# One row maximum over 1024 scores and one fused finish of the attention output

## The diff under test

The row maximum of a tile whose two halves need no mask was taken as two maxima of 512 columns and their minimum after negation; it is now one maximum of 1024 columns, behind a wait for both halves. The tiles with a masked half keep their instructions. The finish of a query tile, a multiplication by the inverse denominator and an addition of the reloaded input, is now one instruction, which waits for the input. The tile hm is gone.

```diff
+        p.wait("vector", T, t_qk)
         p.wait("vector", SC, sc_prev_parity)
         p.wait("vector", GP, lb_gp[rr])
         p.wait("vector", GP, nm_gp[t])
-        if len(halves) == 2 and not masked[0] and not masked[1]:
-            p.wait("vector", T, t_qk - 1)
-            p.emit("vector", lambda e, j=j, rr=rr: e.reduce_max(
-                hm[:, rr:rr + 1], sp[j][:, 0:512], axis=AX.X, negate=True), inc=V)
-            p.wait("vector", T, t_qk)
-            p.emit("vector", lambda e, j=j, rr=rr: e.reduce_max(
-                lb[:, rr:rr + 1], sp[j][:, 512:1024], axis=AX.X, negate=True), inc=V)
-            p.emit("vector", lambda e, rr=rr: e.tensor_tensor(
-                out=lb[:, rr:rr + 1], in0=lb[:, rr:rr + 1], in1=hm[:, rr:rr + 1],
-                op=ALU.min), inc=V)
-        else:
-            ...
+        for h in halves:
+            if masked[h]:
+                ...
+        p.emit("vector", lambda e, j=j, rr=rr, ncol=ncol: e.reduce_max(
+            lb[:, rr:rr + 1], sp[j][:, 0:ncol], axis=AX.X, negate=True), inc=V)
...
-            p.emit("vector", lambda e, r=rr_: e.tensor_scalar(
-                out=O[r][:], in0=O[r][:], scalar1=invl[:, r % 2:r % 2 + 1],
-                scalar2=None, op0=ALU.mult), inc=V)
             p.wait("vector", LDX[2], ldv)
-            p.emit("vector", lambda e, r=rr_: e.tensor_tensor(
-                out=O[r][:], in0=O[r][:], in1=xb[2][:], op=ALU.add), inc=V)
+            p.emit("vector", lambda e, r=rr_: e.scalar_tensor_tensor(
+                out=O[r][:], in0=O[r][:], scalar=invl[:, r % 2:r % 2 + 1],
+                in1=xb[2][:], op0=ALU.mult, op1=ALU.add), inc=V)
```

More of the change, by code:

```diff
@@ L95, in build_program @@
     invl = sb0("invl", [128, 2])
-    hm = sb0("hm", [128, 2])
     bq32 = sb0("bq32", [128, 8]); bksb = sb0("bksb", [128, 8])
@@ L363, in emit_softmax @@
         p.wait("vector", GP, nm_gp[t])
-        if len(halves) == 2 and not masked[0] and not masked[1]:
-            p.wait("vector", T, t_qk - 1)
-            p.emit("vector", lambda e, j=j, rr=rr: e.reduce_max(
-                hm[:, rr:rr + 1], sp[j][:, 0:512], axis=AX.X, negate=True), inc=V)
-            p.wait("vector", T, t_qk)
-            p.emit("vector", lambda e, j=j, rr=rr: e.reduce_max(
-                lb[:, rr:rr + 1], sp[j][:, 512:1024], axis=AX.X, negate=True), inc=V)
-            p.emit("vector", lambda e, rr=rr: e.tensor_tensor(
-                out=lb[:, rr:rr + 1], in0=lb[:, rr:rr + 1], in1=hm[:, rr:rr + 1],
-                op=ALU.min), inc=V)
-        else:
[L375 to L382, removed]
+        for h in halves:
+            if masked[h]:
+                p.emit("vector", lambda e, j=j, h=h: e.tensor_tensor(
+                    out=sp[j][:, h * 512:h * 512 + 512], in0=sp[j][:, h * 512:h * 512 + 512],
+                    in1=masksb[:], op=ALU.add), inc=V)
+        p.emit("vector", lambda e, j=j, rr=rr, ncol=ncol: e.reduce_max(
+            lb[:, rr:rr + 1], sp[j][:, 0:ncol], axis=AX.X, negate=True), inc=V)
         p.emit("vector", lambda e, t=t, rr=rr: e.tensor_tensor(
```

## What the kernel has to compute

```python
def attn(x, W, b):
    q, k, v = jnp.split(jnp.einsum('btc,cd->btd', x, W) + b, 3, axis=-1)
    weights = jnp.einsum('btc,bTc->btT', q, k) / math.sqrt(1024)
    logits = jnp.where(jnp.tril(jnp.ones((T, T))) == 0, -9e15, weights)
    return jnp.einsum('btT,bTc->btc', softmax(logits), v)

x = x + attn(layernorm(x), W, b)
x = x + moe(layernorm(x))   # 8 experts, top 2, plus a shared part
```

## Baseline

| | before |
|---|---|
| time, median of 2 runs | 2575.35 us (2574.75 to 2575.95) |
| the profiled execution, its time | 2571.93 us |
| its span on the slowest core | 2570.4 us |
| spans of the 8 cores | 2563.1 to 2570.4 us |
| TensorE matmul busy | 2151.6 us (84%) |
| VectorE busy | 746.9 us (29%) |
| ScalarE busy | 708.4 us (28%) |

### Profiler output for the unedited kernel

One profiled execution on the slowest core, in us unless ns is written; L12 is line 12 of the kernel. 1 busy time (PEld: TensorE's weight loads), 2 busy tenths in 40 slices (PEclk: granted clock), 3 DMA queues, 4 the chain that ended last, 5 costly groups with the idle time before them and its releaser, 6 DMA issues.

```text
span 2570.4 us, 26530 instructions; the slowest of 8 cores (2563.1 to 2570.4 us)
## 1 busy us (share of the span) xinstructions
PE 2151.6 (84%) x9600; PEld 933.1 (36%) x9600; DVE 746.9 (29%) x1057; ACT 708.4 (28%) x1256; POOL 58.7 (2%) x190
## 2 busy tenths in 40 slices
PE   1437899889898897979780666899999999999999
PEld 0113343334333343434230222344444444444444
DVE  3422432442533525252432111203021120211203
ACT  4304323432433425353524222120211102011120
POOL 0000000000000000000000000000000000000000
PEclk8768999999999998999795878999999999999999
DMA  7462431430523405151413222002211112311013
GB/s 156 106 103 55 84 50 29 93 87 1 117 54 57 105 15 107 33 117 43 99 40 66 49 50 49 1 1 43 56 34 33 33 33 39 60 33 33 1 33 131
DMA packets 204065, 149.74 MB, mean 58 GB/s; under 512 B 176160, under 2 KB 176288, under 8 KB 203936
## 3 DMA queue, kind: packets, MB, share of 16 engines
q1 hardware_dynamic: 189872, 101.88, 17.6%
q0 software_dynamic: 14064, 46.16, 10.3%
HBM read 142.79 MB, written 8.39 MB: 59 GB/s over the span
## 4 chain that ended last, share of the span: by engine, by line
PE 70%; DMA 8%; ACT 8%; DVE 5%; SPq 3%; issue 2%; ACTq 2%; DVEq 2%
PE pO L909 17%; PE sp L888 17%; PE pO L548 9%; PE pO L517 9%; DMA xb<-xkv 4%; PE pO L429 4%; PE sp L349 3%; PE sp L808 3%; PE sp L813 3%; SPq L227 3%; DMA xb<-xq 2%; PE pO L264 2%; PE pO L858 2%; ACTq L51 2%; DVEq L51 2%
## 5 line engine op out<-in xcount | busy, mean ns | idle before, releaser
L888 PE MATMUL sp<-Q_sb,w 128*128 128x512 bf16 x2048 | 443.3, 379 | 0.0
L909 PE MATMUL pO<-w_sb,hb 128*128 128x512 bf16 x2048 | 443.3, 379 | 0.0
L918 DVE SCALAR_TENSOR_TENSOR O<-pO,c_sb,O 128x1024 f32<-128x1024 f32 x128 | 164.3, 1284 | 719.7 <-PE pO L909 719.7
L896 ACT ACTIVATE hb<-sp 128x1024 bf16<-128x1024 f32 x128 | 131.1, 1025 | 752.9 <-PE sp L888 752.9
L429 PE MATMUL pO<-V_sb,PTd 128*128 128x512 bf16 x1088 | 269.1, 404 | 67.9 <-DMA PTd<-P 67.9
L349 PE MATMUL sp<-K_sb,Q_sb 128*128 128x512 bf16 x1088 | 265.0, 401 | 62.2 <-ACT P L402 51.1
L888 PEld LDWEIGHTS sp<-Q_sb,w 128*128 128x128 bf16 x2048 | 200.4, 98 | 241.6
L909 PEld LDWEIGHTS pO<-w_sb,hb 128*128 128x128 bf16 x2048 | 200.4, 98 | 241.6
L517 PE MATMUL pO<-xlnT,wkv_sb 128*128 128x512 bf16 x1024 | 226.4, 384 | 56.8 <-DMA xlnT<-xlnb 56.8
L548 PE MATMUL pO<-wkv_sb,xlnT 128*128 128x512 bf16 x1024 | 232.1, 380 | 0.0
L808 PE MATMUL sp<-Q_sb,wgu 128*128 128x512 bf16 x256 | 111.1, 434 | 103.3 <-DVE hb L827 79.7
(11 more groups left out here) (84 smaller groups left out, 1056.0 us busy)
## 6 DMA issues: line engine op xcount, KB each, us to landing
xb<-xkv SPq DMA_DIRECT2D x64, 512.0 KB, 4.7
xb<-xq SPq DMA_DIRECT2D x32, 512.0 KB, 4.4
w<-w1p POOLq DMA_DIRECT2D x8, 2048.0 KB, 13.9
w_sb<-w2p POOLq DMA_DIRECT2D x8, 2048.0 KB, 14.0
out<-O SPq DMA_DIRECT2D x16, 512.0 KB, 2.6
wkv_sb<-wkvh POOLq DMA_DIRECT2D x2, 2048.0 KB, 29.2
wgu<-wguh POOLq DMA_DIRECT2D x16, 256.0 KB, 5.1
wq_sb<-wqh POOLq DMA_DIRECT2D x1, 2048.0 KB, 21.4
```

Of the source, the lines that this page charges most:

```text
L888: p.emit("tensor", lambda e, e_i=e_i, th=th, fc=fc, dc=dc, nbq=nbq, jj=jj: e.matmul(sp[jj][:, nbq * 512:nbq * 512 + 512], w1_sb[e_i % 2][: ...
L896: p.emit("scalar", lambda e, th=th, fc=fc, jj=jj: e.activation(out=hb[th][:, fc * 1024: fc * 1024 + 1024], in_=sp[jj][:], func=AF.Silu), i ...
L909: p.emit("tensor", lambda e, th=th, tc=tc, fc=fc, nbq=nbq: e.matmul(pO[tc % 2][:, nbq * 512:nbq * 512 + 512], hb[th][:, fc * 1024 + tc * 1 ...
L918: p.emit("vector", lambda e, tl=tl, tc=tc, e_i=e_i: e.scalar_tensor_tensor(out=O[tl][:], in0=pO[tc % 2][:], scalar=c_sb[:, tl * 8 + e_i: t ...
```

## Forecast, written ahead of the run

In attention TensorE sets the pace only partly; at each key block's start the chain runs through a loop with VectorE's queue on it. 10 us (maximum) and 1.5 (finish) off 2575.35 give 2564 us, range 2556 to 2574, 8 chances in 10.

## Timing with the edit

Change in run time: -0.69%.

The changed kernel took 2556.45 us (median of 11 executions), before 2575.35 us. The ratio of the two times is 0.9931 with a 95% interval of 0.9919 to 0.9943: 17.8 us less (0.0069 x 2575.35), between 14.7 and 20.9.

A forecast was written before the change was run, and what follows sets the result against it.

The forecast's parts named there:

- 11.5 us less: Whole kernel: 10 us from the maximum plus 1.5 us from the finish, 2575.35 to 2564; experts and shared part untouched.
- The overlap was worth nothing: Attention, VectorE: the split's first-half maximum does not start during the second half's scores; only 5.5 us idle before 56.
- The forecast's case against itself: Attention: where VectorE is on time, single maximum ends 0.37 us later; all 56 items exposed, 21 us added, 2596 us.
- 0.5 us an item, about 20 items on the chain, 10 us: VectorE's queue, attention: one wide maximum replaces 692 + 692 + 160 ns; twenty items on the chain, others covered by TensorE.
- The fused finish, 1.5 us: Finish of O, 16 tiles: drops 757 ns each but multiplies after the load has landed; 1.5 us less in all.
- The reading that it would run behind its load: Finish of O: fused multiplication comes after the load, where VectorE waited 79.4 us; costs about 0.05 us on the chain.
- the 0.8 us in each of two tiles: Finish of O: gain of 0.8 us in the two tiles where the fused instruction does not wait for its load.

## Looking back

### Why the forecast held, and the term that it missed

The forecast was 2564 us, 11.5 us less: 10 from the merged maximum and 1.5 from the fused finish. Measured were 2556.45 us, 17.8 less, which is 0.45 us inside the low end of the range (2556 to 2574): the range held narrowly, and with some luck, since one of the two causes was not in the sum. The main cause of the measured outcome is the time that the maximum takes in VectorE's queue: with it merged alone the kernel was 0.9962 of before (0.9947 to 0.9977), 9.8 us less, and when a maximum of 256 columns that nothing reads (425 ns) was put into each unmasked item of the changed kernel, it stood at 0.9989 of before (0.9976 to 1.0003). The second cause, about 5 us, is the new place of the tiles, which the forecast did not have.

The overlap was worth nothing: right. The forecast read from VectorE's groups that the first half of the split maximum never began early: 5.5 us of idle time ahead of 56 of them, none of it for TensorE. The trace bears it out item by item: in all 56 items on each of the 8 cores the first half began at least 4.99 us after the last score matmul of its item had ended. VectorE's queue had the update of O in front, behind a value product that TensorE does after both halves of the scores, and at the start of a key block also the row sum of the next token tile, which waits for its load: in one such item on core 7 the scores ended at 660.50 us, the row sum began at 664.85 after 6.30 us of waiting for the load, and the first half at 668.09. The kernel with the merged maximum alone was faster, not slower. The forecast's case against itself, a single maximum that ends 0.37 us later, therefore never arose. Its figure also compares with the wrong end: by the durations (1225 against 692 ns) the single maximum would end 0.53 us after the second half, and 0.37 us after the minimum when the gap is left out.

0.5 us an item, about 20 items on the chain, 10 us: right, in its parts and in its sum. One wide maximum took 1225 ns against 692 + 692 + 160; from maximum to nmnew it was 1.31 us instead of 1.81. The chain of waits before holds the first half 21 times (mean of the 8 cores). In the other items TensorE mostly goes on without a break: its scores waited for the exponential in 21 to 25 of the 72 items of a core. VectorE's whole part of the chain, instructions and their dispatch, was 178.3 us before, 166.6 with the maximum merged alone, 158.3 in the changed kernel, and 172.9 when the unread maximum was added to it (means of the 8 cores, one execution each).

How it reaches the end can be seen on TensorE. Four groups of score matmuls of the third key block before, core 7 (start us, duration us, engine, line, operation, idle us before and what ended it):

```profile
655.20 5.30 PE L349 MATMUL sp<-K_sb,Q_sb 128*128 128x512 bf16 x16 [3.55 <-ACT P L402]
...
672.03 3.61 PE L349 MATMUL sp<-K_sb,Q_sb 128*128 128x512 bf16 x16 [1.17 <-ACT P L402]
...
687.99 3.61 PE L349 MATMUL sp<-K_sb,Q_sb 128*128 128x512 bf16 x16 [1.98 <-ACT P L402]
...
706.74 5.30 PE L349 MATMUL sp<-K_sb,Q_sb 128*128 128x512 bf16 x16 [2.01 <-ACT P L402]
```

and the same items after, with the value product ahead of the last:

```profile
648.72 5.30 PE L348 MATMUL sp<-K_sb,Q_sb 128*128 128x512 bf16 x16 [3.41 <-ACT P L390]
...
664.22 3.62 PE L348 MATMUL sp<-K_sb,Q_sb 128*128 128x512 bf16 x16
...
679.07 3.61 PE L348 MATMUL sp<-K_sb,Q_sb 128*128 128x512 bf16 x16 [0.88 <-ACT P L390]
...
693.34 5.30 PE L417 MATMUL pO<-V_sb,PTd 128*128 128x512 bf16 x16 [2.96 <-DMA PTd<-P]
698.59 3.61 PE L348 MATMUL sp<-K_sb,Q_sb 128*128 128x512 bf16 x16
```

The waits for the exponential get shorter or go; the last of them has turned into a wait of the value product for its transpose. Sixteen matmuls took 5.30 us behind some of the long waits and 3.61 to 3.62 otherwise. Over 240 to 1290 us the mean granted clock of core 7 rose from 0.95 to 0.97 (mean of the cores 0.96 to 0.97), where the two levels are 1.2 and 2.4 GHz. "TensorE: Matmul & The Clock Gate" of the Trainium skill (What's actually happening) says that an idle TensorE goes back to the lower of the two. The trace agrees in the direction. The shorter busy time goes with the shorter waits and is taken here as their result, not as a gain of its own: with the unread maximum added to the changed kernel it was gone again (525.2 us of busy time in both groups against 525.6 before and 518.0 after).

The fused finish, 1.5 us: not confirmed. With the finish fused alone the kernel measured 1.0007 of before (0.9994 to 1.0020). The reading that it would run behind its load was right (the idle time ahead of it grew from 79.4 to 89.3 us); the 0.8 us in each of two tiles is too small for these runs. Next to the merged maximum it showed 2.4 us of the mean span of the cores, with a standard error of 0.7.

The step that failed is the sum, "11.5 us less": it has no term for the removal of the tile hm. hm was 8 bytes a partition, but it lay ahead of all large tiles except O and one scratch tile, and without it they start 32 bytes lower, those of the transposes on multiples of 512 bytes. With the tile gone and every instruction kept, the DMA transposes landed in 2.8 us instead of 3.1; with every instruction changed and the tile kept, they stayed at 3.1. The transposes of the exponentials lie on the chain 8.5 to 10 times: 29.6 us of the chain before and 25.1 with the new places alone, 32.4 with the merged maximum alone and 25.9 with both (means of the 8 cores, one execution each). The two differences, 4.5 and 6.5 us, are near what the mean span of the cores showed over the repeated executions, 2.7 (0.9) and 5.4 (1.6). They do not prove that all of it is transposes: in the same profiles the loads of xb on the chain differ too, by 6.3 us more with the places alone and 7.6 less behind the merged maximum. The merging alone had put 2.8 us more of transposes on the chain (32.4 - 29.6). That once VectorE was quicker the next link was the transpose, which the new places then shortened, is the likely reading of these numbers; it is not shown. So the change as a whole is 10 us of VectorE's time, about 5 of the new places, and a rest of about 2 us in which the finish and the scatter of the runs can't be told apart.

Of the transposes, "DMA: Bandwidth & Descriptors" of the Trainium skill (DMA Transpose, Constraints) asks for tiles at multiples of 32 bytes. Both kernels meet that. The same page (How a descriptor splits into AXI transactions) says that a read that does not begin on a multiple of 256 bytes also fetches what lies before it. That would fit the direction, but no run here shows that this is the mechanism, nor whether a smaller multiple than 512 would do.

### What to carry to other kernels

Before an overlap is split further or given up, look at what ended the idle time ahead of the early instruction: where the queue comes to it late anyway, the split only costs instructions, and of these only the ones on the chain count. When a diff adds or removes a small tile, look where the large ones then lie, and make an experiment that keeps the old places; otherwise the gain of an address is credited to an instruction. Read the other way round, the place of DMA transposed tiles is worth a try by itself, with a small tile added or taken away; here it gave 2.7 us of 2567 alone and 5.4 behind the merged maximum.

### What the runs showed of the hardware that was not expected

A DMA transpose of 128 x 1024 bf16 between tiles that start on multiples of 512 bytes landed in 2.8 us, and in 3.1 to 3.2 us between tiles that start 32 bytes beyond (the exponentials' 72 transfers, medians on core 7 in the four runs of either kind). Whether 64, 128 or 256 bytes would do, and whether the tile read or the tile written matters, was not run. The plain loads of 512 KB of key tokens showed no such step: 4.7 to 4.8 us in the four runs with the old places and 4.5 to 5.0 in the four with the new ones (medians on core 7).
